# A graph-attention layer with a mixture of experts: order of product slots at the border of token groups, place of the output-bias product, and the tick of VectorE's low parts

**Profile.** One profiled execution on the slowest core, in us unless ns is written; L12 is line 12 of the kernel. 1 busy time (PEld: TensorE's weight loads), 2 busy tenths in 40 slices (PEclk: granted clock), 3 DMA queues, 4 the chain that ended last, 5 costly groups with the idle time before them and its releaser, 6 DMA issues.

```text
span 2726.0 us, 47819 instructions
## 1 busy us (share of the span) xinstructions
PE 1879.5 (69%) x15209; PEld 1255.2 (46%) x15209; DVE 1532.1 (56%) x3842; ACT 862.2 (32%) x1975; POOL 1734.0 (64%) x1736
## 2 busy tenths in 40 slices
PE   1725454554554545453349999999999999999987
PEld 1412222222222222221127677676677677776777
DVE  6845545555554555552446665665575665656643
ACT  1411111111111111111224454454454454544555
POOL 0057777777777777773777676676676766766300
PEclk9966666766667666665559999999999999999989
DMA  2445555555555555552754444444444444444200
GB/s 73 153 117 141 140 136 139 141 137 138 140 137 140 140 136 139 141 138 77 208 152 124 127 127 121 126 128 117 125 119 127 127 117 124 126 123 124 58 10 11
DMA packets 170043, 335.32 MB, mean 123 GB/s; under 512 B 36710, under 2 KB 115001, under 8 KB 169910
## 3 DMA queue, kind: packets, MB, share of 16 engines
q0 software_dynamic: 82176, 228.89, 32.8%
q1 hardware_dynamic: 86694, 104.38, 12.6%
q10 hardware_dynamic: 1060, 0.86, 0.1%
HBM read 314.20 MB, written 20.64 MB: 123 GB/s over the span
## 4 chain that ended last, share of the span: by engine, by line
PE 37%; DVE 6%; issue 5%; ACT 3%; POOL 1%; DMA 1%; DVEq 1%; ACTq 0%; POOLq 0%
PE ps L2213 27%; PE ps L1082 7%; ACT m_h_hi L2010 2%; POOL m_gathered_rows L853 1%; DVE m_h_lo L2174 1%; ACT m_h_f L2008 1%; PE ps L2253 1%; DMA m_gathered_rows<-node_rows,m_gather_index 1%; PE ps L1061 1%; PE ps L2241 1%; DVE m_stats L2113 1%; DVE m_xr L2104 0%; PE ps L2234 0%; DVE m_xr L2188 0%; DVE m_onehot L981 0%
## 5 line engine op out<-in xcount | busy, mean ns | idle before, releaser
L853 POOL DMA_INDIRECT m_gathered_rows<-node_rows,m_gather_index x856 | 906.3, 1059 | 381.9 <-issue 245.5
L853 POOL DMA_INDIRECT gathered_rows_e<-node_rows,gather_index_e x856 | 823.9, 963 | 267.4 <-issue 235.5
L2008 ACT ACTIVATE m_h_f<-ps,m_bn_t,m_bn_s 128x512 f32<-128x512 f32 (+1 forms) x416 | 313.9, 755 | 602.2 <-PE ps L2213 602.1
L2174 DVE TENSOR_TENSOR m_h_lo<-m_h_f,m_h_hi 128x512 fp32r<-128x512 f32 (+1 forms) x416 | 275.1, 661 | 380.9 <-ACT m_h_hi L2010 380.0
L1082 PE MATMUL ps<-gathered_rows_e,onehot_e 128*32 128x260 f32 x3578 | 351.0, 546 | 81.4 <-DVE gathered_rows_e L963 81.4
L2010 ACT ACTIVATE m_h_hi<-ps,m_bn_t,m_bn_s 128x512 fp32r<-128x512 f32 (+1 forms) x416 | 311.5, 749 | 0.0
L942 DVE TENSOR_TENSOR e_sum_e<-gathered_rows_e,adm_e 128x28 f32<-128x28 f32 (+1 forms) x123 | 23.1, 188 | 455.6 <-DMA gathered_rows_e<-node_rows,gather_index_e 455.5
L1082 PE MATMUL ps<-m_gathered_rows,m_onehot 128*32 128x257 f32 x3578 | 248.3, 408 | 18.4 <-DVE m_onehot L997 18.4
L963 DVE TENSOR_TENSOR gathered_rows_e<-gathered_rows_e,ps 128x1820 f32<-128x1820 f32 (+1 forms) x123 | 249.5, 2029 | 0.3 <-ACT ps L878 0.3
L1082 PEld LDWEIGHTS ps<-gathered_rows_e,onehot_e 128*32 128x32 f32 x3578 | 139.5, 147 | 231.5 <-issue 206.0
L1061 PE MATMUL ps<-table_now_e,onehot_t_e 128*128 128x24 bf16 x1024 | 47.1, 179 | 286.2 <-DVE onehot_t_e L922 279.8
(11 more groups left out here) (234 smaller groups left out, 3078.3 us busy)
## 6 DMA issues: line engine op xcount, KB each, us to landing
place_rows_e<-edge_places SPq DMA_DIRECT2D x123, 224.0 KB
m_place_rows<-edge_places SPq DMA_DIRECT2D x123, 224.0 KB
gathered_rows_e<-node_rows,gather_index_e POOLq DMA_INDIRECT x856
m_gathered_rows<-node_rows,m_gather_index POOLq DMA_INDIRECT x856
node_rows<-acc SPq DMA_DIRECT2D x49, 132.0 KB, 1.9
node_rows<-acc SPq DMA_DIRECT2D x49, 129.0 KB
m_own<-node_rows SPq DMA_DIRECT2D x12, 516.0 KB, 4.4
inp_f<-in_x_dram SPq DMA_DIRECT2D x48, 128.0 KB, 2.1
```

What stands on the lines that cost most here:

```text
L853: nc.gpsimd.indirect_dma_start(ring[:, c % RING, :], None, rows_dram, bass.IndirectOffsetOnAxis(idx[:, c // HALF, c % HALF:c % HALF + 1], ...
L2008: nc.scalar.activation(h_f[:, r % 2, 0:T], product, ACT.Relu, bias=shift, scale=scale).then_inc(s_hf, 1)
L2174: nc.vector.tensor_tensor(h_lo[:, m, c, 0:T], h_f[:, r % 2, 0:T], h_hi[:, m, c, 0:T].bitcast(F32), ALU.subtract).then_inc(s_hlo, 1)
```

**Starting point.**

| what | value |
|---|---|
| median of 3 runs | 2731.61 us (2728.61 to 2734.67) |
| profiled execution, its own time / span | 2728.36 us / 2726.0 us |
| busy: PE, DVE, ACT, POOL (share of the span) | 69%, 56%, 32%, 64% |
| windows of 110 us from 1430 to 2530 us: PE busy | 101.86 to 104.16 us |
| the same windows: DVE busy, POOL busy | 67.59 to 70.49, 75.45 to 82.30 us |
| the same windows: granted TensorE clock | 0.95 to 0.97 |
| 1320 to 2560 us: POOL's gathers waiting for PE L1082 | 120.7 us, 69 times |

**Task.**

```
x = x + gat(layernorm(x), edges)      # two attention layers over 6250 nodes x 256, 106250 edges with loops
x = x + ffn(layernorm(x))             # dense mixture of 8 experts

def ffn(x, ...):                      # B=6250, F=256, E=8 experts
    w = softmax(x @ Wr + br)
    h = einsum('bfd,edh->bfeh', x, W1) + b1
    h = relu(bn(h, g1, be1, m1, v1))
    h = einsum('bfeh,ehk->bfek', h, W2) + b2
    h = relu(bn(h, g2, be2, m2, v2))
    y = einsum('bfeh,ehd->bfed', h, Wo) + bo
    return einsum('bfed,fe->bfd', y, w)
```

**Modification.** In the plan of the last stage it moves three things. The last two slots of a group (output products of expert 7) take places two later, so that the order at the border of groups is: new slot 0, new slot 1, old slot 46, old slot 47, new slot 2; before it was old 46, new 0, old 47, new 1, new 2. The output-bias product (`share_T`) goes from tick 31 to 34 on TensorE, its copy on VectorE from 29 to 30, the move of the shares (`prob`) from 30 to 32, the adding of the biases from 32 and 34 to 36 and 37, and the load of the next x from tick 29 to 36. VectorE's low part of each hidden product goes one tick later, from one tick behind the product to two. The work itself is unchanged.

```diff
-        "pe": {"transpose": 15, "logits": 19, "shares": 27, "share_T": 31},
+        "pe": {"transpose": 15, "logits": 19, "shares": 27, "share_T": 34},
         "act": {"deviation": 8, "transpose": 16, "split": 20, "softmax": 23},
         "dve": {"last_add": 2, "attention": 3, "attention_b": 5, "stats": 6, "stats_b": 7, "norm": 11,
-                "norm_b": 12, "softmax": 21, "split": 22, "shares": 25, "share_T": 29, "prob": 30, "biased": 32,
-                "biased_b": 34}}
+                "norm_b": 12, "softmax": 21, "split": 22, "shares": 25, "share_T": 30, "prob": 32, "biased": 36,
+                "biased_b": 37}}
     LATE = {"sync": 1, "pe": 0, "act": 0, "dve": 1}
     FIRST_SLOT = 26
     OWN_LOAD = 17
     LOOP_W = 19
-    X_LOAD = 29
+    X_LOAD = 36
...
         def slot_tick(k):
 
-            return FIRST_SLOT + CHUNKS * (k if k < OVERLAP else k + OVERLAP) // SLOTS
+            place = k if k < OVERLAP else k + OVERLAP if k < SLOTS - OVERLAP else k + 2 * OVERLAP
+            return FIRST_SLOT + CHUNKS * place // SLOTS
...
         def plan_of(who):
-            late = LATE[who]
+
+            def tick_of_slot(k):
+                return slot_tick(k) + LATE[who] + (who == "dve" and slots[k][0] == "hidden")
+
             return sorted([(tick, 1, p, 1) for p, tick in PREAMBLE[who].items()]
-                          + [(slot_tick(k) + late - CHUNKS, 2, k, 2) for k in range(SLOTS)
-                             if slot_tick(k) + late >= CHUNKS]
-                          + [(slot_tick(k) + late, 3, k, 1) for k in range(SLOTS) if slot_tick(k) + late < CHUNKS]
+                          + [(tick_of_slot(k) - CHUNKS, 2, k, 2) for k in range(SLOTS)
+                             if tick_of_slot(k) >= CHUNKS]
+                          + [(tick_of_slot(k), 3, k, 1) for k in range(SLOTS) if tick_of_slot(k) < CHUNKS]
```

**Predicted.** TensorE was taken to set the pace in the changed loop, busy about 104 of every 110 us. Waits 50 us plus clock 22 less later low parts 16 gave 56 us gained, so 2676 us, between 2645 and 2712.

**Outcome.** Faster: a run takes 3.3% less time than it did.

The changed kernel takes 2642.4 us (median of 4 runs, 2639.73 to 2644.25) against 2730.82 us; the ratio is 0.9674, 95% interval 0.9657 to 0.9691.

The account below looks back on a forecast made before the run.

Parts of the forecast that it names:

- The waits at the border: At the border of groups, nearly all of TensorE's 2.8 and 1.7 us waits go: 4.5 us a border, 50 us over 11.
- Their reason: At the border, two new hidden products (about 3 us) go ahead of the old output; the shares get three more ticks.
- The cost of the later low parts: Near the unit's start, low parts one tick later come behind VectorE's attention work: adds about 1.5 us a group, 16 us.
- The clock: In the loop, the missing clock costs about 4 us a group; half is taken back, 22 us.
- the second term: The clock gain in the loop: half of about 4 us a group taken back, 22 us.
- The way to the other side: Later low parts hold up TensorE every expert's round, 1 us in 8 rounds of 11 groups: 2748 us; slower 0.07.

**Why the direction was right and the gain too small.**

- **The main cause is the order of the slots at the border of groups.** With the new order alone, the bias product and the low parts left where they were, the kernel took 2636.43 us, ratio 0.9656 (0.9638 to 0.9674) to the kernel before; the whole change took 2642.4 us, ratio 0.9674 (0.9657 to 0.9691). Before, TensorE finished the last hidden product of a group and had next in its program the output product that needs this product's low part, 2.82 us away behind ScalarE's two evictions and VectorE's other work. Now two hidden products of the next group stand in between, and the output starts 0.14 us after its low part is there. (The new order needs the move of the shares and of the load of x a little later; these two were not run by themselves, but none of TensorE's waits in seven whole groups of the kernel before was for either.)
- **The waits at the border: right.** The prediction had 4.5 us a group of waiting go, 50 us over 11 borders. The waits of 2.82, 0.22 and 1.68 us, 4.7 us in the border shown, all went. Over seven groups TensorE's idle time was 6.28 us a group before, and 1.69 us with the new order and the later bias product but the low parts on their old tick: 4.6 us less.
- **Their reason: half right.** The prediction gave the 1.7 us ahead of the bias product to its later place. With the new order alone, and the bias product on its old tick, that wait is gone as well; the later place alone made the kernel 27 us faster (2703.37 us), and beside the new order it is worth nothing that can be measured. The wait had its root on VectorE: its copy of the shares stood behind a low part for which it waited 1.90 us for ScalarE. With only the low parts moved one tick later the copy went first, and that wait was gone too, though the one of 2.82 us became 3.82 us (2699.83 us).
- **The cost of the later low parts: wrong.** The prediction took off 1.5 us a group, 16 us, because near a unit's start the low part would come behind VectorE's attention work. 0.39 us of the 1.5 us was a wait that the kernel before had already, so that its own rows give 1.1 us; and in five of the seven groups before there was no such wait above 0.15 us. The low part does come behind that work, and in the group shown the wait there grew from 0.39 to 1.30 us. But the two waits just behind it were for VectorE too, for output banks to be evicted. These are TensorE's rows near a unit's start, in the kernel before:

```profile
2026.02 0.40 PE L2213 MATMUL ps<-m_w_lo,m_h_hi 128*128 128x256 f32 x2
2026.80 0.73 PE L2213 MATMUL ps<-m_h_hi,m_w_hi 128*128 128x512 f32 x2 [0.39 <-DVE m_h_lo L2174]
...
2029.24 0.73 PE L2213 MATMUL ps<-m_h_hi,m_w_hi 128*128 128x512 f32 x2 [0.50 <-DVE m_xr L2188]
...
2031.32 0.73 PE L2213 MATMUL ps<-m_x_hi,m_w_hi 128*128 128x512 f32 x2 [0.42 <-DVE m_xr L2188]
...
2035.00 0.51 PE L2213 MATMUL ps<-m_w_hi,m_h_hi 128*128 128x256 f32 x2 [0.65 <-DVE m_h_lo L2174]
```

  and in the changed kernel (old lines 2213, 2174 and 2188 are 2217, 2178 and 2192 there):

```profile
1985.24 0.40 PE L2217 MATMUL ps<-m_w_lo,m_h_hi 128*128 128x256 f32 x2
1986.94 0.73 PE L2217 MATMUL ps<-m_h_hi,m_w_hi 128*128 128x512 f32 x2 [1.30 <-DVE m_h_lo L2178]
...
1988.73 0.72 PE L2217 MATMUL ps<-m_h_hi,m_w_hi 128*128 128x512 f32 x2
...
1990.21 0.62 PE L2217 MATMUL ps<-m_x_hi,m_w_hi 128*128 128x512 f32 x2
...
1993.84 0.51 PE L2217 MATMUL ps<-m_w_hi,m_h_hi 128*128 128x256 f32 x2 [0.74 <-DVE m_h_lo L2178]
```

  The waits for output banks are gone, and the stretch from the first to the last of these rows took 8.98 us before and 8.60 us after. With the low parts back on their old tick and the rest of the change in place, the kernel took 2641.88 us, ratio 0.9677 (0.9658 to 0.9696): no difference. TensorE's idle time was then 1.69 us a group against 2.05 us, so the later low parts cost 0.36 us of waiting, 4 us over 11 borders, and the kernel's time doesn't show even that.
- **The clock: the right mechanism, too small a size.** The prediction took the clock's loss as 4 us a group and half of it, 2 us, as won; it gave no reason for the half. TensorE's busy time for the same products fell by 3.77 us a group, from 100.51 to 96.74 us, and the granted clock of the loop rose from 0.96 to 0.99. By the granted clocks of the single groups (0.94 or 0.97 before, 0.98 or 1.00 after) about 3 us of that is the clock, an estimate: the clock that was missing, times the length of the group, is about 4 us before and a little over 1 us after. Not all of it need be: at an equal clock, groups run at 1.00 throughout were busy 95.8 us in the changed kernel, and 97.0 to 97.1 us with only the bias product moved. What makes that difference no run shows; the profile models the ends of TensorE's products, so how a group divides into idle and busy time is rough.
- **The sum.** In the seven groups 4.23 us of idle time and 3.77 us of busy time are 8.0 us a group, 88 us over 11 borders (7.8 us a group over all ten whole groups). The forecast of 56 us was 50 us for the waits, 22 us for the clock, and 16 us taken off for the low parts; the same three terms came out at about 50, 41 (as busy time) and 4 us. So some 20 us were missing in the second term, which counted clock alone and only half of it, and 12 us were taken off for a cost that didn't come. Both errors lie on the same side.
- **The way to the other side**, low parts that hold up TensorE in every expert's round, did not happen: over seven groups each has two waits for low parts, both near the unit's start.
- **Left open: when the clock falls.** It is not bound to a wait as such. With only the bias product moved, a group with waits of 2.82, 0.22 and 0.83 us was run at a granted clock of 1.00, and another, with 2.46, 0.22 and 0.81 us, at 0.97. Where a wait of 1.1 us was put back ahead of the bias product in the changed kernel, busy time rose by 0.33 us. Busy time was 96.7 to 97.6 us in the four kernels with at most 1.1 us of waiting at the border, 98.0 and 98.2 us with about 4 us, and 100.5 us with 4.7 us. That goes together; no run shows what decides a single group. The Trainium skill (TensorE: Matmul & The Clock Gate, Part 1: The HAM clock gate) states that the window in which the chip watches activity runs freely, not in step with the kernel; by that, equal waits could be followed by either clock. The granted clocks above are means over stretches and don't show that window.

**What to carry to other kernels.**

Where an engine that works in program order meets a product that needs the result of the product just ahead of it, put independent work of the next tile between the two, as much as the other engines need for the round trip (here 2.8 us). Before charging a cost for work moved later on a helper engine, look whether the next waits of the main engine are for the same helper: if so, one wait may only take the place of the others. And sum a loop over whole iterations as idle and busy time apart, and hold the busy time against the granted clock: here busy time for the same products gave nearly as much as the waits, and by an estimate about 3 of its 3.8 us a group went with the clock.

**What the runs showed of the hardware that I had not expected.**

The parts of the change don't add up: alone the new order, the later low parts and the later bias product gave 94, 31 and 27 us (2730.59 us less 2636.43, 2699.83 and 2703.37 us), together 88 us. The last two owe theirs mostly to shorter busy time, by 2.5 and 2.3 us a group with 0.2 and 0.7 us less idle time, so a kernel can gain a per cent from a moved wait that it still pays. In the changed kernel the clock still falls behind the bias product in five of the seven groups, with no wait ahead of it; this is the stretch of 5.5 us behind one (window, its length, busy time of PE, PEld, DVE, ACT and POOL, granted clock, DMA share, GB/s):

```profile
1929.86:1935.37 5.51, 5.51 (x21) 4.26 (x19) 1.90 (x7) 1.39 (x2) 3.78 (x4) 0.76 0.83 259
```

The granted clock of 0.76 is a mean over its two levels, 1.2 and 2.4 GHz. Over the 16.5 us ahead of it (1913.36 to 1929.86 us) the engine was busy throughout at a granted clock of 1.00. Groups without such a dip took 97.9 us, those with one 99.1 to 99.2 us. Nor is the bias product the only place. With the new order alone the clock fell in three of the seven groups, once behind the bias product and twice shortly behind the router's products, again with TensorE busy throughout:

```profile
2108.00:2112.00 4.00, 4.00 (x33) 3.87 (x30) 1.68 (x8) 0.44 (x2) 2.35 (x3) 0.60 0.29 73
```
